# First attention: one value group per head pair, a rounded output projection, and swapped bias engines

### What does this kernel compute?

```python
def _L0_attn_ref(x, W_qkv, b_qkv, W_o, b_o):
    normed = x * jax.lax.rsqrt(jnp.mean(x * x, axis=-1, keepdims=True) + EPS)
    qkv = normed @ W_qkv.T + b_qkv
    qkv = qkv.reshape(*qkv.shape[:-1], N_HEADS, D_HEAD, 3)
    q, k, v = (qkv[..., 0], qkv[..., 1], qkv[..., 2])
    scores = jnp.einsum('bqhd,bkhd->bhqk', q, k)
    causal_mask = jnp.triu(jnp.ones((seq, seq), dtype=bool), k=1)
    scores = jnp.where(causal_mask, -jnp.inf, scores)
    attn = jax.nn.softmax(scores, axis=-2)
    z = jnp.einsum('bhqk,bkhd->bqhd', attn, v)
    z = z.reshape(*z.shape[:-2], N_HEADS * D_HEAD)
    return z @ W_o.T + b_o
```

### What does the change do?

The values of the next batch are made one group to a pair in eight pairs, from the fifth pair of a batch to the fourth of the next one, each between the query projection and the output projection. The transposes and the hi/lo split of the next batch's input move two pairs back (pair 1 or 2 to pair 3). The output projection becomes three float32r passes: `W_o` is split into hi and lo at setup, ScalarE copies z as its rounded hi half, and VectorE subtracts for the lo half. The query bias moves to ScalarE, the key bias to VectorE.

```diff
-        woT = sb("woT", [P, NPR, D])
+        woT_hi = sb("woT_hi", [P, NPR, D], F32R)
+        woT_lo = sb("woT_lo", [P, NPR, D], F32R)
...
+        def v_at(g, first, last_turn):
+            n, j = (g - 4) // VG + 1, (g - 4) % VG
+            if (n == 0 and first) or (n == 2 and last_turn):
+                return None
+            return n, j
...
             def output(T, g):
...
-                nc.tensor.matmul(bank[6][:, :], woT[:, p, :], zT[g % 2][:, :], start=p == 0, stop=p == NPR - 1)\
+                nc.tensor.matmul(bank[6][:, :], woT_hi[:, p, :], z_hi[g % 2][:, :], start=p == 0, stop=False)
+                nc.tensor.matmul(bank[6][:, :], woT_lo[:, p, :], z_hi[g % 2][:, :], start=False, stop=False)
+                nc.tensor.matmul(bank[6][:, :], woT_hi[:, p, :], z_lo[g % 2][:, :], start=False, stop=p == NPR - 1)\
                     .then_inc(s["o"], 1)
...
-                    second = 3 <= g < 3 + VG // 2
-                    third = NPR + 3 <= g < NPR + 3 + VG // 2 and not last_turn
+                    group = v_at(g, first, last_turn)
...
-                    if second:
-                        v_group(T, 1, 2 * (g - 3), misc())
-                    if third:
-                        v_group(T, 2, 2 * (g - NPR - 3), misc())
+                    if group:
+                        v_group(T, *group, misc())
...
-                    if g == 1:
+                    if g == 3:
                         transposes(T, 1, misc(0))
...
-                    if second:
-                        v_group(T, 1, 2 * (g - 3) + 1, misc())
-                    if third:
-                        v_group(T, 2, 2 * (g - NPR - 3) + 1, misc())
...
+            def split_z(T, g, first):
+                dve.wait_ge(s["zh"], T.at(G0, g + 1))
+                dve.wait_ge(s["o"], T.at(G0, before(g - 1, first)))
+                nc.vector.tensor_tensor(z_lo[g % 2][:, :], bank[5][:, :], z_hi[g % 2][:, :].bitcast(F32), ALU.subtract)\
+                    .then_inc(s["zl"], 1)
...
                     mask_max(T, g, 0, 0)
+                    if g >= 2 or not first:
+                        split_z(T, g - 2, first)
                     mask_max(T, g, 0, 1)
-                    if more:
-                        bias_q(T, g + 1)
                     mask_max(T, g, 1, 0)
                     mask_max(T, g, 1, 1)
...
                     for i in (2, 3):
                         for h in range(2):
                             mask_max(T, g, i, h)
+                    if more:
+                        bias_k(T, g + 1)
...
                     exponent(T, g, 0, 0, first)
+                    if more:
+                        bias_q(T, g + 1)
                     exponent(T, g, 0, 1, first)
                     exponent(T, g, 1, 0, first)
                     exponent(T, g, 1, 1, first)
-                    if g == 2:
-                        round_y(T, 1)
...
-                    if more:
-                        bias_k(T, g + 1)
                     for i in (2, 3):
                         for h in range(2):
                             exponent(T, g, i, h, first)
+                    if g == 3:
+                        round_y(T, 1)
```

More of the change, by code:

```diff
@@ L134, in macaron_kernel @@
         vscaled = [sb(f"vscaled{i}", [P, 2 * TPB, DH]) for i in range(2)]
-        zT = [sb(f"zT{i}", [P, S]) for i in range(2)]
+        z_hi = [sb(f"z_hi{i}", [P, S], F32R) for i in range(2)]
+        z_lo = [sb(f"z_lo{i}", [P, S], F32R) for i in range(2)]
         mv = sb("mv", [P, TPB, 2])
@@ L201, in weight_groups @@
                     load["qkv"], 48) for g in range(3 * NPR // 4)]
-            wo = [([stage[:, O0 + 4 * g + k, :] for k in range(4)], woT[:, 4 * g:4 * g + 4, :], None, load["wo"], 16)
+            wo = [([stage[:, O0 + 4 * g + k, :] for k in range(4)], woT_hi[:, 4 * g:4 * g + 4, :], woT_lo[:, 4 * g:4 * g + 4, :], load["wo"], 16)
                   for g in range(NPR // 4)]
@@ L820, in macaron_kernel @@
         MISC = 2 * (1 + VG)
+        MISC_0 = VG // 2 - 1
+        def v_at(g, first, last_turn):
[3 more added lines that the diff above has]
+            return n, j
         def attn0_tensor(pe):
@@ L875, in attend @@
                 pe.wait_ge(s["vs"], T.at(G0, g + 1))
-                pe.wait_ge(s["zc"], T.at(G0, g))
+                pe.wait_ge(s["zl"], T.at(G0, g))
                 for kt in range(TPB):
@@ L884, in output @@
                 p = g % NPR
-                pe.wait_ge(s["zc"], T.at(G0, g + 1))
+                pe.wait_ge(s["zl"], T.at(G0, g + 1))
                 if p == 0:
                     pe.wait_ge(s["oT"], T.at(2, g // NPR))
-                nc.tensor.matmul(bank[6][:, :], woT[:, p, :], zT[g % 2][:, :], start=p == 0, stop=p == NPR - 1)\
+                nc.tensor.matmul(bank[6][:, :], woT_hi[:, p, :], z_hi[g % 2][:, :], start=p == 0, stop=False)
+                nc.tensor.matmul(bank[6][:, :], woT_lo[:, p, :], z_hi[g % 2][:, :], start=False, stop=False)
+                nc.tensor.matmul(bank[6][:, :], woT_hi[:, p, :], z_lo[g % 2][:, :], start=False, stop=p == NPR - 1)\
                     .then_inc(s["o"], 1)
@@ L899, in body @@
             def body(T, first, last_turn):
-                use = 1 if first else 0
+                use = VG - MISC_0 if first else 0
                 def misc(k=1):
@@ L904, in misc @@
                     use += k
-                    return T.at(MISC, VG - 1 + use - k)
+                    return T.at(MISC, MISC_0 + use - k)
                 for g in range(G0):
                     more = g + 1 < G0 or not last_turn
-                    second = 3 <= g < 3 + VG // 2
-                    third = NPR + 3 <= g < NPR + 3 + VG // 2 and not last_turn
+                    group = v_at(g, first, last_turn)
                     scores(T, g, 0, first)
@@ L934, in body @@
                             v_group(T, 0, j, j)
-                    if g == 1:
+                    if g == 3:
                         transposes(T, 1, misc(0))
-                    if g == NPR + 1 and not last_turn:
+                    if g == NPR + 3 and not last_turn:
                         transposes(T, 2, misc(0))
                     if g == 2 and not first:
-                        out_transpose(T, -1, misc(), 2)
+                        out_transpose(T, -1, misc(), 1)
                     if g == NPR + 2:
-                        out_transpose(T, 0, misc(), 2 if last_turn else 3)
-                    if second:
-                        v_group(T, 1, 2 * (g - 3) + 1, misc())
-                    if third:
-                        v_group(T, 2, 2 * (g - NPR - 3) + 1, misc())
+                        out_transpose(T, 0, misc(), 2)
                     if g >= 1 or not first:
@@ L953, in body @@
                     out_transpose(T, 1, misc(), 2)
-                assert use == MISC + 1 - VG if last_turn else use == MISC
+                assert use == MISC + 1 - VG // 2 if last_turn else use == MISC
             pe.wait_ge(after("attn0"), 1)
@@ L983, in v_bias, with bias_k @@
                                         bv[:, half * S:(half + 1) * S], ALU.add).then_inc(s["misc"], 1)
[L985 to L988, removed]
+            def bias_k(T, g):
+                dve.wait_ge(s["pk"], T.at(G0, g + 1))
+                nc.vector.tensor_scalar(k2[g % 2][:, :], bank[4][:, :], bqk[:, g % NPR, 1:2], None, ALU.add)\
+                    .then_inc(s["ke"], 1)
             def mask_max(T, g, i, h):
@@ L1025, in body @@
                             v_bias(T, 0, j)
[L1026 to L1029, removed]
+                    if group:
+                        v_bias(T, *group)
                     if g == 0:
@@ L1034, in body @@
                     if g == NPR and last_turn:
-                        next_stats(dve, "attn0", s, T, s["misc"], 1 + 2 * VG)
+                        next_stats(dve, "attn0", s, T, s["misc"], 2 * VG)
                     if g == 1:
@@ L1041, in body @@
                         next_norm_vector(dve, "attn0", s, T)
-                    if g == 2:
-                        split_y(T, 1)
-                    if g == NPR + 2 and not last_turn:
-                        split_y(T, 2)
                     for i in (2, 3):
@@ L1053, in body @@
                             v_bias(T, 0, j)
[L1054 to L1057, removed]
+                    if g == 3:
+                        split_y(T, 1)
+                    if g == NPR + 3 and not last_turn:
+                        split_y(T, 2)
                     if g == 2 and not first:
@@ L1062, in body @@
                 if last_turn:
+                    split_z(T, G0 - 2, first)
                     inverse(T, G0 - 1)
+                    split_z(T, G0 - 1, first)
                     add_out(T, 1)
@@ L1072, in attn0_vector @@
             dve.wait_ge(setup["mask"], 2)
-            bias_q(Turn(0), 0)
+            bias_k(Turn(0), 0)
             steps(dve, 2, body)
@@ L1084, in round_y, with bias_q @@
```

(24 more changed lines are left out.)

### Where does the old version spend its time?

The page is one execution under the profiler, slowest core; times in us unless marked ns, Lnnn a source line. Parts: engine busy times, 40 slices in busy tenths (PEclk is TensorE's granted clock), DMA queues, the critical chain, the costliest instruction groups (busy, mean ns, idle before and its releaser), DMA issues. The chain is left out here.

```text
span 1471.9 us, 22429 instructions
## 1 busy us (share of the span) xinstructions
PE 1289.4 (88%) x5818; PEld 769.6 (52%) x5818; DVE 977.7 (66%) x3054; ACT 738.8 (50%) x1913; POOL 305.9 (21%) x407
## 2 busy tenths in 40 slices
PE   4999998899999999999999699999867678866675
PEld 4666665454555555555554366666444445644453
DVE  4566665566666666666665366666599976669895
ACT  3444443366676666666667244444444434344442
POOL 1000001111121112112111000000166641126663
PEclk8999999799999999999999899999988989988887
DMA  8222221000000000000000122222000000000002
GB/s 228 72 80 80 78 81 36 1 1 1 1 1 1 2 2 0 1 0 1 1 1 1 44 73 86 79 72 88 23 1 1 1 0 1 1 1 0 1 0 57
DMA packets 32407, 44.11 MB, mean 30 GB/s; under 512 B 3944, under 2 KB 14384, under 8 KB 32304
## 3 DMA queue, kind: packets, MB, share of 16 engines
q1 hardware_dynamic: 32304, 42.97, 9.7%
HBM read 40.60 MB, written 2.36 MB: 29 GB/s over the span
## 5 line engine op out<-in xcount | busy, mean ns | idle before, releaser
L995 DVE CUSTOM_DVE_ANT_0 bank<-bank,mask_kq 128x512 f32<-128x512 f32 (+3 forms) x512 | 238.7, 519 | 189.9 <-PE bank L870 189.9
L1097 ACT ACTIVATE arena<-bank,nmax 128x512 f32<-128x512 f32 (+3 forms) x512 | 264.4, 525 | 158.2 <-DVE nmax L995 154.0
L646 ACT ACTIVATE hbuf<-tbuf 128x512 f32<-128x512 f32 x256 | 161.4, 633 | 251.3 <-DVE tbuf L544 247.7
L544 DVE SCALAR_TENSOR_TENSOR tbuf<-bank,wb 128x512 f32<-128x512 f32 x256 | 175.3, 691 | 160.0 <-PE bank L750 144.5
L757 PE MATMUL bank<-hbuf,downT 128*128 128x512 f32 x512 | 264.1, 599 | 11.5 <-ACT hbuf L646 11.5
L748 PE MATMUL bank<-yT_hi,upT_hi 128*128 128x512 f32 x256 | 184.9, 722 | 0.7 <-DVEq L321 0.7
L870 PE MATMUL bank<-q,k 64*128 64x512 f32 (+3 forms) x1024 | 175.0, 461 | 2.1 <-ACT arena L1097 1.2
L1154 POOL TENSOR_TENSOR vscaled<-arena,rinv 128x512 f32<-128x512 f32 x64 | 66.8, 1044 | 445.4 <-DVE rinv L1000 445.4
L879 PE MATMUL bank<-arena,vscaled 128*64 128x512 f32 (+3 forms) x1024 | 152.0, 439 | 0.0
L870 PEld LDWEIGHTS bank<-q,k 64*128 64x128 f32 x1024 | 89.1, 188 | 85.3 <-issue 37.4
L1390 PE MATMUL bank<-fdT,arena 128*128 128x128 f32 x384 | 70.7, 329 | 66.9 <-ACT arena L1329 66.7
(11 more groups left out here) (167 smaller groups left out, 2219.9 us busy)
## 6 DMA issues: line engine op xcount, KB each, us to landing
wb<-w_scratch SPq DMA_DIRECT2D x128, 256.0 KB, 3.1
out_dram<-x_res SPq DMA_DIRECT2D x1, 2048.0 KB, 8.7
arena<-in_L_attn_W_qkv_dram SPq DMA_DIRECT2D x3, 512.0 KB, 8.4
arena<-in_L_ffn_w_down_dram SPq DMA_DIRECT2D x1, 1024.0 KB, 7.1
arena<-in_L_attn_W_o_dram SPq DMA_DIRECT2D x1, 512.0 KB, 6.8
x_res<-in_L_attn_x_dram SPq DMA_DIRECT2D x1, 256.0 KB, 2.7
w_scratch<-wT SPq DMA_DIRECT2D x16, 16.0 KB, 1.4
arena<-in_L_ffn_w_down_dram SPq DMA_DIRECT2D x1, 176.0 KB, 3.3
```

The lines of the kernel that those rows point to most:

```text
L544: nc.vector.scalar_tensor_tensor(tbuf[g % 3][:, :], bank[g % 3][:, :], 0.0, wb[g // CPE % WBR][:, :], ALU.max, ALU.mult).then_inc(s["t"], 1)
L646: nc.scalar.activation(hbuf[g % 3][:, :], tbuf[g % 3][:, :], ACT.Square).then_inc(s["h"], 1)
L995: nc.vector.tensor_tensor_reduce(bank[c % 4][:, 0:w], bank[c % 4][:, 0:w], mask_kq[:, 0:w], -1.0, FAR, ALU.add, ALU.min, nmax[g % 2][:, m: ...
L1097: nc.scalar.activation(prob[g % 2][:, h, ROWS[kt]:ROWS[kt + 1]], bank[c % 4][:, 0:S - kt * P], ACT.Exp, scale=-1.0, bias=nmax[g % 2][:, m: ...
```

### How long did it take before?

| what | value |
|---|---|
| time, median of three runs (lowest to highest) | 1472.49 us (1468.18 to 1475.03) |
| the profiled execution: its own time, its span | 1473.64 us, 1471.9 us |
| TensorE busy, share of the span | 88% |
| VectorE, ScalarE, GpSimd busy | 66%, 50%, 21% |
| 520 to 600 us, inside this attention: TensorE, VectorE, ScalarE busy | 78.30, 50.02, 52.71 of 80 us |
| granted TensorE clock there | 1.00 |
| from one query projection to the next, a pair with two value groups | 8.92 us |
| the same, a pair without (transposes of the output in it take 0.58) | 8.59 us |
| one query-bias add on VectorE, one key-bias add on ScalarE | 0.74, 0.69 us |

### What was predicted before the run?

The prediction took TensorE to bound the attention: its pairs fall from about 538 to 520 us at 8.12 each, 18 us saved, against an estimated 1.5 us more setup. It forecast 1456 us, between 1441 and 1472.

### What happened to the run time?

New time over old: 0.9961, so close to no change.

The changed kernel takes 1466.93 us (median of 20 executions; 1462.73 to 1470.37) against 1472.55 us for the kernel before, timed beside it: a ratio of 0.9961, 95% interval 0.9952 to 0.9970, so 5.6 us or 0.4% less. The forecast was 1456 us.

A forecast was written before the change was run, and what follows sets the result against it.

The forecast's parts named there:

- the value groups: In the attention, 28 of 64 pairs take 8.92 us with two value groups; dropping the second saves 0.90 us each.
- the wait term: TensorE's new waits for the lo half, the query bias and later exponentials, mostly covered by other work: 0.25 us a pair.
- the hole in front of the key projection: In pairs without value groups, the key projection waits for VectorE's query bias; work moved there would cover most of the latency.
- The pairs without groups: 36 of the 64 attention pairs, priced at 8.0 us each: 8.59 with output transposes of 0.58 in it.
- The output projection: Two float32 passes holding TensorE about 0.85 us become three passes at 0.23, for 0.70: 0.15 us less a pair.
- The setup: Splitting the output weights adds two VectorE subtractions at setup, an estimated 1.5 us.
- The way to the slower side: TensorE waits fully for 0.7 us operations on VectorE and ScalarE: about 8.6 us a pair, 1482 us; chance of slower 0.08.

### Why the prediction missed

The forecast was 18 us less in this attention, and 1456 us in all; the time fell by 5.6 us, the attention by 8.3 (531.8 to 523.5 us from the first pair to the last). The direction was right, and so was the main mechanism, the value groups. The step that failed is the wait term: 0.25 us a pair was allowed for TensorE's new waits, and the path that sets most pairs, through the key bias at the end of VectorE's list, was not in it.

**The value groups: right, in kind and about in size.** The forecast took the second group out of 28 pairs of 8.92 us and let the one that stays fill the hole in front of the key projection. Those two steps are what happened: with the new places of the groups alone, the rest as before, the kernel takes 1446.7 us, 27 us less than before, at 8.02 us a pair with a group. By the forecast's own terms this step was worth 24.7 us (28 x 8.92 + 36 x 8.0 less 56 x 8.02 + 8 x 8.0), and the attention became 23.0 shorter.

**The pairs without groups were priced too high.** The forecast subtracted 0.58 us for the output's transposes from a pair of 8.59 and had 8.0; plain pairs without groups took 7.86: the score step ahead of the transposes also held TensorE longer, 1.42 us to the next start where it is 1.27 in a pair with groups. A group that moves into such a pair so adds 0.16 us and not 0.02; over the 28 pairs that got one that is about 4 us of the 24.7.

**The output projection: the saving went.** Three rounded passes for two float32 passes were to save 0.15 us a pair. With the key bias moved out of the way, a pair of the changed kernel takes 7.99, against 8.02 with the groups alone: 0.03 is left of it, and an estimated 0.13 goes into the key projection's wait for the later query bias. Pairs with and without a group then take the same, 7.99 and 8.00 us, so TensorE's work is not what sets them; that it is this wait is read from the trace, and no run took it away. With the rounded output and the biases on their old engines, the subtraction for the lo half stands on VectorE ahead of the query bias, and the kernel takes 1478.5 us, 32 more than with the groups alone.

**The waits: the wrong path, and this is the main cause.** The forecast allowed 0.25 us a pair for waits at the output projection, at the key projection and at the later exponentials. It overlooked the key bias, which the change puts last in VectorE's list, behind all eight masks. This closes a serial ring: first scores, first mask, first exponential, query bias on ScalarE, key projection, third score step, four masks, key bias on VectorE, next first scores. The ring takes 8.09 to 8.35 us in most pairs, 8.09 also where no group is in them, and TensorE waits at its end. The rounded output and the swapped biases together were to cost 64 x (0.25 - 0.15) = 6.4 us net; in the attention they cost 523.5 - 508.8 = 14.7. Moving the key bias alone ahead of the last four masks gives 7.9 of that back and brings the changed kernel from 1466.9 to 1456.0 us. That this is the forecast's own number is in part luck. The 6.8 us that the two parts still cost there are close to the 6.4 allowed, but they do not lie where the allowance put them: the plain pair is 7.99 and not 8.12, and most of the loss is at the borders and ends named below.

**The setup.** The split of the output weights was estimated at 1.5 us. At the start of the program the first matmul that has to wait for it stands idle for 1.56 us in the changed kernel, against 0.68 in the same place before: 0.9 more.

**The swap does cost.** The groups with the swapped biases and a float32 output take 1459.5 us, 12.8 more than the groups alone, and the first scores' wait for the key bias is back (25 times, 5.3 us by the profile). So the price goes with the ring; the swap with the key bias ahead of the last masks and a float32 output was not run. The swap was paid to soften the subtraction's cost: of the 32 us that the rounded output costs with the biases on their old engines it takes about 11 back.

**The way to the slower side** was TensorE waiting for both 0.7 us operations ahead of the second exponential, 8.6 us a pair. That did not come: in a traced pair the scores of the third step start 0.90 us after the key projection, as they do (0.89) with the key bias moved, and plain pairs stay at 8.09 to 8.35.

What the runs leave open: after the key bias is moved, 9 us still lie between this kernel and the groups alone. Their stages differ by 515.6 - 508.8 = 6.8 us, by the traces mostly at the first pair, at the batch borders (8.37 against 7.94 us where a batch begins in the loop turns), between the two loop turns, and in the last batch, where pairs without a group take 8.0 instead of 7.86 and the last two pairs 1.8 us more. No run separated these.

### What carries over to other kernels?

When an engine reads 98% busy, follow the next round's first operation back to its own counterpart one round earlier; if the sum of that ring is longer than the engine's work, less work on it buys nothing. A pair that holds less work and takes as long (8.09 us with a value group and without) is the sign of it. Put a short operation that closes such a ring into the hole where its engine waits anyway: the same operation, four masks earlier, was worth 11 us. And price the parts of a combined change one by one: here one part was worth 27 us and the other two took some 20 of them back.

### What did the runs show of the hardware that was not expected?

The end of the ring is slower in the loop turns, whose waits compare against register values, than in the unrolled turns. The hand-over from the key bias to the first scores took 0.25 us in the loop (453.73 + 0.75 to 454.73) and 0.10 in the last turn of the same kernel:

```profile
723.11 0.75 DVE L992 TENSOR_SCALAR k<-bank,bqk 128x512 f32<-128x512 f32 x1
...
723.96 1.35 PE L880 MATMUL bank<-q,k 64*128 64x512 f32 x8
```

It shows only where this link binds: 8.15 against about 8.28 us with the groups and the swapped biases, but 8.02 in both kinds of turn with the groups alone. Whether the register waits are the reason was not tried.
